# mLSTM cell: gate matmuls alternate with the second transposition of h and with the first score group of the next step

## The diff under test

For all steps but the last two, each of the four transpositions of the second h is followed by one of the first four gate passes, and each of the four matmuls of the next step's first score group by one of the next four; the last four gate passes follow. The waits of the gates stand ahead of the transpositions now, and those of the scores ahead of the first score matmul. In the last step but one the transpositions are followed by that score group alone. The scores of the very first step move to the end of `front`. What is computed stays the same.

```diff
-            def gates(n):
+            def gates_ready(n):
                 pe.wait_ge(S["xt_lo_done"], n.count(2, 2))
                 pe.wait_ge(S["cols_done"], n.count(1))
-                cols_of = [slice(k * GATES, (k + 1) * GATES) for k in range(KD)]
-                product(gb[0:GATES, 0:TOK], [(w["gate"][0][:, s], w["gate"][1][:, s], xt_hi[:, k], xt_lo[:, k])
-                                             for k, s in enumerate(cols_of)]).then_inc(S["gates_done"], 1)
+            def gate_pass(n, i):
+
+                k, part = i // 3, i % 3
+                s = slice(k * GATES, (k + 1) * GATES)
+                last = nc.tensor.matmul(gb[0:GATES, 0:TOK], w["gate"][1 if part == 1 else 0][:, s],
+                                        xt_lo[:, k] if part == 2 else xt_hi[:, k], start=(i == 0), stop=(i == GATE_PASSES - 1))
+                if i == GATE_PASSES - 1:
+                    last.then_inc(S["gates_done"], 1)
...
-            def scores(n, c, g):
+            def scores_ready(n, c, g):
                 pe.wait_ge(S["a_done"], n.count(4, 2 * c + g))
                 pe.wait_ge(S["k_stacked"], n.count(48, 48))
                 pe.wait_ge(S["q_stacked"], n.count(48, 48))
...
+            def first_scores(n):
+                pe.wait_ge(S["og_tanh_done"], n.count(2, 2))
+                scores(n, 0, 0)
...
+            def turn_h_and_gates(n, after):
+
+                pe.wait_ge(S["ho_done"], n.count(2, 2))
+                gates_ready(after)
+                for k in range(KD):
+                    turn_h_part(n, 1, k)
+                    gate_pass(after, k)
+
+            def first_scores_and_gates(n, after):
+
+                pe.wait_ge(S["og_tanh_done"], n.count(2, 2))
+                scores_ready(n, 0, 0)
+                for j in range(HG):
+                    score(n, 0, 0, j)
+                    gate_pass(after, KD + j)
+                for i in range(KD + HG, GATE_PASSES):
+                    gate_pass(after, i)
...
                     q_proj(f)
-                pe.wait_ge(S["og_tanh_done"], n.count(2, 2))
-                scores(n, 0, 0)
                 if ahead:
                     pe.wait_ge(S["y_done"], n.count(2))
                     k_proj(f)
...
-                turn_h(n, 1)
                 if ln_ahead:
-                    gates(n + 2)
+                    turn_h_and_gates(n, n + 2)
+                    first_scores_and_gates(f, n + 2)
+                else:
+                    turn_h(n, 1)
+                    if ahead:
+                        first_scores(f)
                 out_proj(n, 1)
```

More of the change, by code:

```diff
@@ L1161, in turn, with gates @@
                     last.then_inc(S["turned"], 1)
-            def gates(n):
+            GATE_PASSES = 3 * KD
+            def gates_ready(n):
                 pe.wait_ge(S["xt_lo_done"], n.count(2, 2))
                 pe.wait_ge(S["cols_done"], n.count(1))
-                cols_of = [slice(k * GATES, (k + 1) * GATES) for k in range(KD)]
-                product(gb[0:GATES, 0:TOK], [(w["gate"][0][:, s], w["gate"][1][:, s], xt_hi[:, k], xt_lo[:, k])
-                                             for k, s in enumerate(cols_of)]).then_inc(S["gates_done"], 1)
+            def gate_pass(n, i):
[5 more added lines that the diff above has]
+                    last.then_inc(S["gates_done"], 1)
+            def gates(n):
+                gates_ready(n)
+                for i in range(GATE_PASSES):
+                    gate_pass(n, i)
             def qk_part(bank, n, base):
@@ L1214, in scores, with score @@
                 pe.wait_ge(S["q_stacked"], n.count(48, 48))
+            def score(n, c, g, j):
                 s = slice(c * C, (c + 1) * C)
+                last = nc.tensor.matmul(s_b[:, j * C:(j + 1) * C], k_stack[:, j, g, s], q_stack[:, j, g, s], start=True, stop=True)
+                if j == HG - 1:
+                    last.then_inc(S["s_done"], 1)
+            def scores(n, c, g):
+                scores_ready(n, c, g)
                 for j in range(HG):
-                    last = nc.tensor.matmul(s_b[:, j * C:(j + 1) * C], k_stack[:, j, g, s], q_stack[:, j, g, s], start=True, stop=True)
-                last.then_inc(S["s_done"], 1)
+                    score(n, c, g, j)
+            def first_scores(n):
+                pe.wait_ge(S["og_tanh_done"], n.count(2, 2))
+                scores(n, 0, 0)
             def numerator(n, c):
@@ L1240, in state_product, with turn_h_part @@
                 last.then_inc(S["n_done"], 1)
+            def turn_h_part(n, c, k):
+                last = nc.tensor.transpose(wb[c][:, k * P:(k + 1) * P], ho[:, k * P:(k + 1) * P], ident[:, :])
+                if k == KD - 1:
+                    last.then_inc(S["hot_mm"], 1)
             def turn_h(n, c):
@@ L1244, in turn_h @@
                 for k in range(KD):
-                    last = nc.tensor.transpose(wb[c][:, k * P:(k + 1) * P], ho[:, k * P:(k + 1) * P], ident[:, :])
-                last.then_inc(S["hot_mm"], 1)
+                    turn_h_part(n, c, k)
+            def turn_h_and_gates(n, after):
[12 more added lines that the diff above has]
+                    gate_pass(after, i)
             def out_proj(n, c):
@@ L1268, in front @@
                 gates(n + 1)
+                first_scores(n)
                 pe.wait_ge(S["k_w_done"], 2)
```

## The computation

```python
q, k, v = x @ Wq.T, x @ Wk.T, x @ Wv.T          # 8 heads, DQK 32, DV 64; x after a layer norm
i_pre, f_pre = soft_cap(x @ Wi.T + bi), soft_cap(x @ Wf.T + bf)     # the gates
m_new = maximum(f_t + m, i_t)                   # scan over the tokens
C = exp(f_t + m - m_new) * C + exp(i_t - m_new) * (k_t outer v_t)
h_t = (q_t * scale @ C) / (maximum(|q_t * scale @ n|, exp(-m_new)) + 1e-6)
h_norm = layer_norm(h) * ln_w + ln_b
y = (sigmoid(x @ Wog.T) * h_norm) @ Wout.T
```

## Baseline

| | us |
|---|---|
| median of 3 runs | 2142.71 |
| the profiled execution's own time | 2142.15 |
| its span in the profile | 2140.3 |
| TensorE matmuls busy | 2069.8 (97%) |
| TensorE weight loads busy | 1748.6 (82%) |
| VectorE busy | 1611.2 (75%) |
| ScalarE busy | 1211.1 (57%) |
| GpSimd busy | 577.9 (27%) |

### Profiler output for the unedited kernel

One profiled execution on the slowest core, in us unless ns is written; L12 is line 12 of the kernel. 1 busy time (PEld: TensorE's weight loads), 2 busy tenths in 40 slices (PEclk: granted clock), 3 DMA queues, 4 the chain that ended last, 5 costly groups with the idle time before them and its releaser, 6 DMA issues. The chain is left out here.

```text
span 2140.3 us, 37023 instructions
## 1 busy us (share of the span) xinstructions
PE 2069.8 (97%) x12096; PEld 1748.6 (82%) x12096; DVE 1611.2 (75%) x3159; ACT 1211.1 (57%) x2379; POOL 577.9 (27%) x657
## 2 busy tenths in 40 slices
PE   6999999997999999999999999999996999999998
PEld 4888888886888888888888888888875788888886
DVE  7777777775878787877778787878776777777775
ACT  5877778784443434343434434343432777778776
POOL 3221222211233332324232333323241221222211
PEclk9999999999999999999999999999996999999999
DMA  4211222124565564646565655556463111122111
GB/s 157 94 59 59 78 78 78 53 103 135 149 172 161 148 171 138 186 129 180 141 176 155 165 156 153 168 142 181 130 183 106 59 60 59 78 78 78 59 39 59
DMA packets 102157, 254.59 MB, mean 119 GB/s; under 512 B 10368, under 2 KB 19088, under 8 KB 90080
## 3 DMA queue, kind: packets, MB, share of 16 engines
q1 hardware_dynamic: 96608, 244.16, 37.9%
q10 hardware_dynamic: 5328, 9.52, 1.4%
q0 software_dynamic: 176, 0.34, 0.0%
HBM read 169.83 MB, written 84.15 MB: 119 GB/s over the span
## 5 line engine op out<-in xcount | busy, mean ns | idle before, releaser
L396 DVE TENSOR_TENSOR ffn_h_lo<-ffn_hb,ffn_h_hi 128x512 fp32r<-128x512 f32 x512 | 353.2, 690 | 149.9 <-ACT ffn_h_hi L316 143.7
L312 ACT ACTIVATE ffn_hb<-ffn_hb,w_b 128x512 f32<-128x512 f32 x512 | 338.8, 662 | 84.5 <-PE ffn_hb L431 69.3
L316 ACT ACTIVATE ffn_h_hi<-ffn_hb 128x512 fp32r<-128x512 f32 x512 | 307.3, 600 | 16.3
L818 ACT ACTIVATE cell_wt<-cell_wt,cell_cols 128x128 f32<-128x128 f32 x512 | 160.1, 395 | 124.7 <-DVE cell_wt L980 124.7
L728 POOL TENSOR_TENSOR cell_state_bd<-cell_state,w_head_mask 128x260 f32<-128x260 f32 x128 | 100.5, 805 | 280.0 <-DVE cell_state L1014 276.4
L1149 PE MATMUL cell_wb<-vo_hi,cell_xt_hi 128*128 128x512 f32 x384 | 158.8, 413 | 6.4 <-ACT cell_og L798 6.2
L1151 PE MATMUL cell_wb<-vo_lo,cell_xt_hi 128*128 128x512 f32 x384 | 151.0, 393 | 0.0
L1150 PE MATMUL cell_wb<-vo_hi,cell_xt_lo 128*128 128x512 f32 x384 | 150.1, 391 | 0.0
L276 POOL TENSOR_TENSOR ffn_xb<-x_first,w_b_half 128x512 f32<-128x512 f32 x64 | 86.7, 1384 | 232.3 <-DVE out_buffer L363 224.6
L276 POOL TENSOR_TENSOR ffn_xb<-ffn_x_odd,w_b_half 128x512 f32<-128x512 f32 x64 | 87.3, 1396 | 225.0 <-DVE out_buffer L363 225.0
L1230 PEld LDWEIGHTS cell_n_b<-cell_v,cell_a 128*128 128x128 f32 x1024 | 137.8, 196 | 8.9 <-DVE cell_a L987 0.8
(11 more groups left out here) (193 smaller groups left out, 5902.1 us busy)
## 6 DMA issues: line engine op xcount, KB each, us to landing
cell_d_wide<-cell_d_scratch SPq DMA_DIRECT2D x32, 1024.0 KB, 5.9
cell_k_stack<-cell_k_scratch SPq DMA_DIRECT2D x96, 256.0 KB, 4.0
cell_q_stack<-cell_q_scratch SPq DMA_DIRECT2D x96, 256.0 KB, 6.2
x_after_ffn<-out_buffer SPq DMA_DIRECT2D x16, 1024.0 KB, 3.9
x_first<-x_after_ffn SPq DMA_DIRECT2D x32, 512.0 KB, 7.3
out_buffer<-x_after_ffn SPq DMA_DIRECT2D x32, 512.0 KB, 4.1
cell_k_scratch<-cell_k_parts SPq DMA_DIRECT2D x32, 512.0 KB, 6.7
cell_q_scratch<-cell_q_parts SPq DMA_DIRECT2D x32, 512.0 KB, 3.5
```

Source lines behind the costliest of these rows:

```text
L312: nc.scalar.activation(bank[:, :], bank[:, :], ACT.Gelu_apprx_tanh, bias=b1[:, j:j + 1]).then_inc(gelu_done, 1)
L316: nc.scalar.activation(h_hi[:, j % RING], bank[:, :], ACT.Copy).then_inc(h_hi_done, 1)
L396: nc.vector.tensor_tensor(h_lo[:, j % RING], h_bank[j % RING][:, :], as_f32(h_hi[:, j % RING]), ALU.subtract)\
L818: last = nc.scalar.activation(wt[:, g, j, c], wt[:, g, j, c], ACT.Exp, bias=cols[:, n.parity, c, r:r + 1])
```

## Timing with the edit

The edit cost 0.89% of the run time.

The changed kernel takes 2161.11 us (median of 4 runs, 2160.8 to 2163.77) where the kernel before takes 2142.95 us (median of 4 as well). The ratio is 1.0089, with a 95% interval from 1.0076 to 1.0101, so it is slower by 18 us. The prediction was 2138.7 us with a range up to 2147. The profiled execution took 2161.28 us, its span is 2159.5 us, 19.2 us more than before.

A forecast was written before the change was run, and what follows sets the result against it. TensorE's stream was taken to bound the cell: 0.40 us saved at the scores' old place, less some 0.3 us later output projection, nets about 0.13 us a step, 4 us over 30 steps, so 2138.7 us; range 2133 to 2147.

The forecast's parts named there:

- TensorE sets the pace in the cell: In the cell: matmuls follow one another almost without a gap through a whole step of 34.6 us.
- the score group's old place would close up: Ahead of `k_proj`: the score group leaving its place saves 0.40 us a step and a little start-up.
- a short wait or none: At the moved scores: the expected middle course for the `q_stack` transfer, which they want at about 1047.05.
- the scores were to come at about 0.8: At the step's end: moved scores want `q_stack` at about 1047.05, with transpositions starting at 1046.25.
- The strongest way to the other side: `q_stack`'s third transfer lands last: TensorE stands 0.55 us, output projection 0.6 us later, about 2148 us; no separate chance given.
- The delay of the last transposition: Three gate passes ahead of it: 0.42 us without overlap, about 0.3 us with; output projection starts some 0.3 us later.
- 0.09 us each: At a step's end: four transpositions take 0.35 us, from 1046.25 to 1046.60, about 0.09 us each.
- the hoped-for overlap: In the alternated pairs: short matmuls' weight loads hide behind gate passes, bringing the delay from 0.42 to about 0.3 us.

## Afterwards

### Why the prediction was wrong

The prediction was 2138.7 us, with 2133 to 2147, and the measured time is 2161.11 us. The main cause is the wait for the `q_stack` transfer: the first score group, moved to the end of the step in the midst of the gate passes, comes there before its operand has landed, and the eight gate passes and the output projection behind it wait with it. With first scores that read a constant tile in place of the stacked q and k and so wait for no transfer, and nothing else changed, the kernel took 2148.22 us, 13 us less.

Point by point:

- That TensorE sets the pace in the cell is right. Its waits, and not longer work elsewhere, make up most of the loss: its busy time grew by 3 us, the span by 19.
- That the score group's old place would close up was right: `q_proj` and `k_proj` now take 5.59 us together, where before it was 5.99 us with the scores between them (means of 29 steps). The gain of 0.40 us a step is there.
- The step that failed is "a short wait or none" for the transfer, as a middle course. In 29 steps the scores start 1.55 us behind the first transposition in the mean, 2.26 at the most, where with nothing to wait for they start at 0.94. The bounds had been read from the trace of before (5.3 to 6.8 us from issue to landing, over all three transfers of two steps), but the scores need the third of the three. In one step of the changed kernel the three took 5.4, 6.2 and 6.9 us, the third the longest. The trace of before had it already: there, over 29 steps, the third landed 1.58 us behind the first transposition in the mean and never under 0.92, while the scores were to come at about 0.8. The strongest way to the other side that the prediction named had this mechanism, at 2148 us, and was undersized: it put the output projection 0.6 us later than before, where in the mean it came 0.81 us later (2.82 against 2.01 us behind the first transposition), and it left out the front and the last two steps, which grew by 6.7 us together.
- The delay of the last transposition was put at about 0.3 us, and at most 0.42; it is 0.39 us, so the bound held and the middle was too low. The last one starts 0.71 us behind the first, where before it was 0.33 (the four span 0.60 us from the first start to the last end, and the last takes 0.27). The prediction's 0.09 us each was a misreading: the 0.35 us run to the start of the gate pass behind them, which comes only 0.03 us after the last of them, and the four are 0.11 us apart. A pair of transposition and gate pass takes 0.23 us, as much as the two took apart, 0.11 and 0.12, so the hoped-for overlap didn't show. With the alternation alone the kernel took 2159.94 us, 17 us more than before: TensorE stood 0.37 us a step waiting for the low part of the turned h. In the whole change the score group fills that gap and the transfer's wait covers it, so this loss doesn't come on top.
- Not seen at all: the gates' waits, now ahead of the transpositions. The low part of the next x is ready at 1018.89 in one step of the changed kernel (VectorE's second half ends at 1017.62 + 1.27), and the transposition that needs none of it starts at 1019.00. The start of the first transposition behind the pass ahead of it went from 0.24 to 0.36 us in the mean, and back to 0.24 with the transpositions in one piece ahead of these waits (a kernel that took 2165.06 us). This is about 0.12 us a step and most of what stays (0.14 us a step) once the transfer's wait is gone; the output projection, then still 0.38 us later than before, takes nearly all of the 0.40 us that the scores' old place gives.
- Also left out: the front and the last step but one, where the scores have no gate passes ahead of them or between them. The front waits 1.40 us for the transfer and the last step but one 3.15 us. With the scores free of the transfer, the front and first step took 1.8 us less than in the changed kernel and the last two steps 4.8 us less. That is 6.6 us of the 14.6 us by which the two profiled spans differ, nearly half.

Part of the loss at the end is the clock. The view by stretches (stretch, length, then busy time of PE, PEld, DVE, ACT and POOL, the granted TensorE clock, DMA share, GB/s) has the output projection of the last step but one, first in the kernel before, then in the changed one:

```profile
1603.00:1607.50 4.50, 3.09 (x16) 2.37 (x14) 1.98 (x3) 1.12 (x2) 1.44 (x2) 1.00 0.89 188
```

```profile
1623.00:1628.00 5.00, 5.00 (x13) 3.59 (x12) 0.00 (x0) 0.00 (x0) 0.00 (x0) 0.50 0.00 0
```

The timeline of the kernel before has the first and the last of its twelve passes:

```profile
1604.75 0.50 PE L1149 MATMUL cell_wb<-cell_out_hi,cell_hot_hi 128*128 128x512 f32 x1 [1.41 <-DVE cell_hot_lo L1046]
...
1607.41 0.40 PE L1151 MATMUL cell_wb<-cell_out_lo,cell_hot_hi 128*128 128x512 f32 x1
```

Before, TensorE idled 1.41 us ahead of it and ran it at the full granted clock (2.4 GHz), a pass every 0.23 us. After 3.15 us of idling it runs at half (1.2 GHz), a pass every 0.43 us. From the start of its first pass to that of its last it takes 4.80 us (1622.85 to 1627.65) in place of 2.66, 2.1 us more. The page "TensorE: Matmul & The Clock Gate" of the Trainium skill, Part 1, says that the throttled clock is the state of rest and that activity releases it; the trace agrees, 0.50 behind the wait and 1.00 without it.

What stays open: with only the scores moved, behind all twelve gate passes, the kernel took 2148.15 us, 5 us more than before. That loss is put down to the front and the last two steps by one trace alone, of an execution of 2151.85 us, where they grew by 2.1 and 4.3 us and the 29 steps between by 0.6 us together; a kernel that moves the scores in the loop only was not tried.

### What to carry to other kernels

Before work is moved forward, look up when its last operand lands, take the last of a series of transfers at its longest time, and do it for the first and the last round too, where nothing is left to hide behind. Filler belongs behind a producer whose result another engine must still work on, not in between its parts: three short passes ahead of the last transposition delayed the whole chain by 0.38 us. When two costs wait at the same point, each may be as large alone as both together, so only runs that take away one at a time tell which one sets the time.

### What the runs showed of the hardware

Alternating two kinds of short matmuls gained with one kind and not with the other. The first matmul behind a group of another kind can start early and then takes longer itself (in the kernel before a gate pass started 0.03 us after the last transposition, and the next gate pass 0.20 us after it), so a group is measured here with the first pass behind it, up to the start of the second one. In the kernel before those second passes were

```profile
1046.80 0.28 PE L1150 MATMUL cell_gb<-cell_xt_hi,gate_lo 128*40 128x256 f32 x1
...
1054.54 0.28 PE L1150 MATMUL cell_wb<-cell_xt_hi,qk_lo 128*128 128x256 f32 x1
```

Four transpositions and a pass took 0.55 us (from 1046.25), four scores and a pass 0.57 us (from 1053.97). Less 0.12 us for the pass, both are 0.11 us each. A pair of score and gate pass takes 0.18 us, less than the sum of 0.23. A pair of transposition and gate pass takes 0.23 us, the sum. This held in every kernel here that alternates them. Four pairs with scores save 0.2 us a step. With scores that waited for no transfer they did so too, but the output projection then waited for the low part of the turned h, so it gained nothing by it.

The page "TensorE: Matmul & The Clock Gate" of the Trainium skill, in "Step-by-step: what each phase is for", says that the engine pulls a weight load ahead of running matmuls if it goes to the background buffer. The pairs of scores, 0.18 us against 0.23, are in accord with that, but no run here shows that a weight load is what they save; the pairs of transpositions save nothing, and why was not tried.
